# Expert 0's slabs loaded in block 15 without the table, x1 rows of the last stage on a semaphore of their own, copies of the second half placed anew

**Profile.** The page is one execution under the profiler, slowest core; times in us unless marked ns, Lnnn a source line. Parts: engine busy times, 40 slices in busy tenths (PEclk is TensorE's granted clock), DMA queues, the critical chain, the costliest instruction groups (busy, mean ns, idle before and its releaser), DMA issues.

```text
span 4580.2 us, 90882 instructions; the slowest of 8 cores (4464.1 to 4580.2 us)
## 1 busy us (share of the span) xinstructions
PE 4367.6 (95%) x35258; PEld 3292.9 (72%) x35258; DVE 1565.1 (34%) x4258; ACT 1066.9 (23%) x1939; POOL 780.1 (17%) x841
## 2 busy tenths in 40 slices
PE   3999999999899799999999999999999999999997
PEld 2777877777677577777777777777777766677765
DVE  6677677676200000000000000000000356545656
ACT  3344344342112112222222222222122111111111
POOL 0000000000232222222222222222222000000000
PEclk7999999999999899999999999999999999989999
DMA  9888989872984958237382717171113745555444
GB/s 159 158 154 143 150 154 158 134 147 75 186 133 96 179 95 187 68 90 174 78 185 69 194 56 199 51 203 44 35 37 123 243 153 160 165 184 178 156 162 158
DMA packets 177488, 626.61 MB, mean 137 GB/s; under 512 B 81744, under 2 KB 82000, under 8 KB 134736
## 3 DMA queue, kind: packets, MB, share of 16 engines
q0 software_dynamic: 117168, 354.23, 41.3%
q1 hardware_dynamic: 59904, 266.59, 16.9%
HBM read 1512.33 MB, written 262.67 MB: 388 GB/s over the span
## 4 chain that ended last, share of the span: by engine, by line
PE 70%; DVE 15%; DMA 8%; issue 4%; ACT 1%; another core or an unknown queue 1%; DVEq 1%; SPq 0%; ACTq 0%; POOL 0%; POOLq 0%
PE ps L313 48%; PE ps L337 19%; DMA fx<-x_d 6%; DVE st L679 2%; DVE fy L942 2%; PE ps L362 2%; DVE fy L932 2%; DVE st L944 1%; DVE frb L965 1%; DMA wdn<-wdn_d,wix 1%; DVE rsm L574 1%; DVE rsm L572 1%; DVE ln L576 1%; DVE st L646 1%
## 5 line engine op out<-in xcount | busy, mean ns | idle before, releaser
L313 PE MATMUL ps<-xT,wgu 128*128 128x256 bf16 x24992 | 2796.8, 274 | 77.6 <-DMA wgu<-wgu_in,wix 49.1
L313 PEld LDWEIGHTS ps<-xT,wgu 128*128 128x128 bf16 x24992 | 2451.7, 98 | 392.0 <-issue 84.5
L337 PE MATMUL ps<-wdn,act 128*128 128x512 bf16 x6248 | 1412.8, 381 | 23.0 <-DVE fy L942 14.4
L337 PEld LDWEIGHTS ps<-wdn,act 128*128 128x128 bf16 x6248 | 600.2, 98 | 701.2 <-issue 65.7
L603 DVE TENSOR_TENSOR act<-sil,ps 128x256 bf16<-128x256 f32 x605 | 253.3, 420 | 2399.7 <-ACT sil L457 2399.7
L457 ACT ACTIVATE sil<-ps 128x256 f32<-128x256 f32 x605 | 230.4, 383 | 1744.0 <-PE ps L313 1709.9
L1114 POOL DMA_INDIRECT wgu<-wgu_in,wix x429 | 424.1, 989 | 1213.5 <-PE ps L313 971.8
L486 ACT ACTIVATE ys<-ps 128x512 f32<-128x512 f32 x440 | 261.1, 594 | 336.6 <-PE ps L337 297.9
L495 ACT ACTIVATE xT<-ps 128x1024 bf16<-128x1024 bf16 x220 | 225.0, 1024 | 356.1 <-PE ps L362 356.1
L1118 POOL DMA_INDIRECT wdn<-wdn_d,wix x156 | 154.1, 988 | 660.5 <-PE ps L337 657.6
L514 ACT ACTIVATE fra<-fx,ln 128x2048 f32<-128x2048 bf16 x32 | 64.1, 2002 | 486.1 <-DVE ln L956 486.1
(11 more groups left out here) (137 smaller groups left out, 1618.8 us busy)
## 6 DMA issues: line engine op xcount, KB each, us to landing
yr_d<-ys SPq DMA_DIRECT2D x156, 512.0 KB, 2.7
wdn_d<-wdn_in POOLq DMA_DIRECT2D x32, 1408.0 KB, 37.7
ysh_d<-ys SPq DMA_DIRECT2D x64, 512.0 KB, 4.6
fy<-ysh_d SPq DMA_DIRECT2D x32, 1024.0 KB, 19.6
out<-frb SPq DMA_DIRECT2D x32, 1024.0 KB, 6.5
xb<-x POOLq DMA_DIRECT2D x32, 512.0 KB, 11.0
x_d<-xb SPq DMA_DIRECT2D x32, 512.0 KB, 5.8
xn_d<-xr SPq DMA_DIRECT2D x32, 512.0 KB, 4.0
```

What stands on the lines that cost most here:

```text
L313: m = t.matmul(bank[:, part * 256:(part + 1) * 256], wgu[i][:, hc * 256 + part * 128: hc * 256 + part * 128 + 128], xT[:, hc * 256:(hc + 1 ...
L337: m = t.matmul(bank[:, :], act[:, fc * 256 + tt * 128: fc * 256 + tt * 128 + 128], wdn[h4][:, fc * 512:(fc + 1) * 512], start=(fc == 0), s ...
```

**Starting point.**

| what | before |
| --- | --- |
| median of 3 runs | 4575.93 us |
| the profiled execution: its own time | 4582.08 us |
| the profiled execution: span of the slowest core (core 3) | 4580.2 us |
| spans of cores 0 to 7 | 4464.1, 4487.3, 4579.8, 4580.2, 4467.0, 4503.0, 4530.0, 4523.7 us |
| TensorE busy, core 3 | 4367.6 us (95%) |
| core 3, first gate-up of block 15 / 16 / 17 starts at | 1137.3 / 1200.6 / 1275.7 us |
| core 3, an undisturbed routed block | 59.2 us |
| core 3, longest wait of TensorE for the slabs of block 22 | 40.6 us, ending at 1614.07 us |
| the same longest wait on core 1, 2, 5, 6, 7 | 22.8, 41.3, 23.5, 37.3, 34.4 us |
| core 3, an undisturbed block of the last stage | 57.4 us |

**Computes.**

```python
x = x + _layernorm(_L0_attn_ref(_layernorm(x)))          # dilated attention, 16 heads, segments of 512
x = x + _layernorm(_L0_ffn_ref(_layernorm(x), gate, gate_up, down, shared_gate_up, shared_down))

def _L0_ffn_ref(x, ...):                                  # 8 experts, F = 1408, top 2, H = 2048
    scores = jax.nn.softmax(x @ gate_weight.T, axis=-1)
    topk_w, topk_idx = jax.lax.top_k(scores, 2)
    gu  = jnp.einsum('th,efh->tef', x, gate_up_weights)
    act = _silu(gu[..., :F]) * gu[..., F:]
    y   = jnp.einsum('tef,te,ehf->th', act, combine, down_weights)
    sgu = x @ shared_gate_up.T                            # shared expert, Fs = 2 * F
    return y + (_silu(sgu[:, :Fs]) * sgu[:, Fs:]) @ shared_down.T
```

**Patch.** In block 15 the direct load `load_zero` fetches expert 0's slabs from `wgu_in` and `wdn_d` without a table. After all 15 of them GpSimd gathers the rows of block 17, waits for the table and issues the 15 table loads of block 16 again; `tb(4)` of routed block 0 is now 1 where its expert is 0, so that these move nothing. TensorE waits in block 16 for both. The gather of block 16's rows moves from slab 3 to slab 8. The four shared down slabs are cast in the first half (3 copies a block), six gate-up slabs after the loads of blocks 17 and 18, and the first five are loaded by block 55 as float32. The x1 rows signal `d_fx`, for which only the residual on ScalarE waits.

```diff
         def w_loads(B):
-            return 1 if B < R0 else (B - R0 + 2 if B < S0 else NR + 2)
+            return 1 if B < R0 else (B - R0 + 3 if B < S0 else NR + 3)
...
             def residual(g, tt):
                 n = 2 * g + tt
                 s.wait_ge(v_ln4, n + 1)
+                s.wait_ge(d_fx[tt], 16 * (g + 1))
...
-                mark(v.memset(tbe[:, 4 * 40: 4 * 40 + 1], 0.0))
+                mark(v.tensor_scalar(tbe[:, 4 * 40: 4 * 40 + 1], tbe[:, 3 * 40: 3 * 40 + 1], 0.0,
+                                     None, op0=ALU.is_equal))
...
                     if c == 0:
-                        v.wait_ge(d_fl[tt], 32 * (g + 1))
+                        v.wait_ge(d_fl[tt], 16 * (g + 1))
...
             def load_second(i):
-                if i < NF:
+                if i < 5:
+                    g.dma_start(wgu[i][:, :],
+                                sgu_in[(NF + i) * 128:(NF + i + 1) * 128, :]).then_inc(d_w[i], 16)
+                elif i < NF:
                     g.dma_start(wgu[i][:, :], sgu_d[i * 128:(i + 1) * 128, :]).then_inc(d_w[i], 16)
...
+            def load_zero(i):
+
+                if i < NF:
+                    g.dma_start(wgu[i][:, :], wgu_in[i * 128:(i + 1) * 128, :]).then_inc(d_w[i], 16)
+                else:
+                    o = (i - NF) * 128
+                    g.dma_start(wdn[i - NF][:, :], wdn_d[o: o + 128, :]).then_inc(d_w[i], 16)
...
-                    for n in range((k - 2) * 32 // 12, (k - 1) * 32 // 12):
-                        cast_down(n)
+                    for n in range(3 * (k - 2), 3 * (k - 1)):
+                        if n < 4 * NE:
+                            cast_down(n)
+                        else:
+                            cast_shared(NF + n - 4 * NE)
+            for i in range(15):
+                if i == 8:
+                    g.wait_ge(v_tix, 1)
+                    for p in range(2):
+                        g.wait_ge(d_xn2[p], 32 * (NG // 2))
+                    fetch_rows(R0)
+                if i == NF:
+                    g.wait_ge(d_wdb, 16 * 4 * NE)
+                slab_free(R0 - 1, i)
+                load_zero(i)
+            fetch_rows(R0 + 1)
             g.wait_ge(v_wix, 1)
-            for j in range(R0, S0):
+            for i in range(15):
+                g.wait_ge(d_w[i], 16 * 2)
+                load_routed(R0, i)
+            for j in range(R0 + 1, S0):
+                if j + 1 < S0:
+                    fetch_rows(j + 1)
                 for i in range(15):
-                    if j == R0 and i == 3:
-                        g.wait_ge(v_tix, 1)
-                        for p in range(2):
-                            g.wait_ge(d_xn2[p], 32 * (NG // 2))
-                        fetch_rows(j)
-                    if i == (10 if j == R0 else 0) and j + 1 < S0:
-                        fetch_rows(j + 1)
-                    if i == NF and j == R0:
-                        g.wait_ge(d_wdb, 16 * 4 * NE)
                     slab_free(j - 1, i)
                     load_routed(j, i)
-                for i in {1: range(4), 2: range(4, 8), 5: range(8, 12),
-                          6: range(12, 15)}.get(j - R0, ()):
+                for i in {1: (5, 6, 7), 2: (8, 9, 10)}.get(j - R0, ()):
                     cast_shared(i)
-            g.wait_ge(d_shb, 16 * 15)
             for i in range(15):
+                if i == 5:
+                    g.wait_ge(d_shb, 16 * 10)
                 slab_free(S0 - 1, i)
                 load_second(i)
...
-                y.dma_start(fx1[tt][:, :], x1_d[n * 128:(n + 1) * 128, :]).then_inc(d_fl[tt], 16)
+                y.dma_start(fx1[tt][:, :], x1_d[n * 128:(n + 1) * 128, :]).then_inc(d_fx[tt], 16)
```

More of the change, by code:

```diff
@@ L217, in build_program @@
         d_fl = [sem(f"d_fl{i}") for i in range(2)]
+        d_fx = [sem(f"d_fx{i}") for i in range(2)]
         d_xtl = sem("d_xtl")
```

**Estimate beforehand.** The prediction took TensorE (95% busy) to bound the kernel, with gains only where it waits. On core 3 it summed 4576 - 42 - 28 + 34 = 4540 us, 8 in 10 between 4508 and 4568.

**Outcome.** The kernel now needs 1.1% less time.

The changed kernel takes 4521.07 us (median of 4 runs, of which three took 4518.2 to 4521.5 us) against 4573.98 us for the kernel before, timed beside it. The ratio is 0.9885, with a 95% interval of 0.9837 to 0.9933: 1.15% faster, about 53 us. Some runs, of the kernel before and of most others here, found a whole die at a lower clock for much of the run and took several per cent longer; one is in the median of 4521.07 us, and every ratio and all times further down leave them out.

A forecast was written before the change was run, and what follows sets the result against it.

The forecast's parts named there:

- the three mechanisms: On cores 2 and 3: block 22's wait gone (about 42 us), last stage freed (about 28), block 16 delayed (34 lost).
- The last stage: Routed sums starting without fx remove most of TensorE's 19.9 and 14.4 us waits for VectorE: about 28 us gained.
- The wait before block 22: Empty loads no longer behind four casting copies: about 42 us gained on cores 2, 3; about 25 on 1, 5.
- Block 16, the first routed one: Empty table loads queue behind direct loads; block 16 starts about 1249 us, block 17 about 1309: 34 us lost, every core.
- -36 us forecast: Core 3's summed change: 42 us and 28 us gained, 34 us lost, from 4576 to 4540 us.
- cores 0 and 4 would get slower and stay below: Cores 0 and 4, at 4464 and 4467 us before, get slower but stay below core 3's forecast 4540 us.

**Why the prediction was right or wrong.**

The forecast was 4540 us, between 4508 and 4568, faster. The kernel took 4521.07 us. The direction held, and so did the three mechanisms. The size of the last stage (blocks 55 to 70) was wrong by more than the whole error, and two waits were not foreseen. That the sum came within 19 us is partly luck, as its misses have opposite signs.

**The main cause of the gain is the semaphore of the x1 rows.** In the last stage VectorE's routed sums waited for `fx`, which they do not read. With nothing but an own semaphore for it, the kernel before fell from 4566.89 us (median of 11 runs) to 4510.15 and 4516.04 us; with the wait put back into the changed kernel it took 4558.88 to 4585.72 us again (ratio to the kernel before 1.0018). The other two parts, the copies placed anew and the direct loads for block 16, cancel each other on the slowest core.

**The last stage: mechanism right, size wrong.** The prediction said that starting the routed sums without x1 ends most of TensorE's waits for VectorE, and gave it 28 us. On core 3 the rest of the last stage after block 55 became 74.0 us shorter. 35 us are the waits themselves, all gone instead of most of them. 30 us are a stretch in which cores 2 and 3 ran at 0.81 of the clock in the profile before; the prediction took them as given and had no term for them. About 3 us are a shorter end behind the last matmul (23 us before, 20 us after); the rest, some 6 us, is not assigned. The 30 us should not be credited to the change: short stretches of 0.81, of 4 to 38 us, appear in profiles of kernels with and without the waits. But the term of 28 us was too small without them as well. Of the 16 other runs of the kernel before whose cores are listed none can hold such a long stretch (mean granted clock of cores 2 and 3 at 0.982 to 0.985, against 0.977 in the profiled run). In the 11 of them on one chip core 3 ended at 4557.1 us in the median, and with the semaphore alone, on that chip, at 4508.2 and 4502.9 us. So on core 3 the waits and the slower matmuls behind them cost some 50 us where the clock does not dip; the 35 us of waiting in the profile are fewer at least in part because TensorE has next to none inside the slow stretch. Over these runs core 3 ended anywhere from 4525 to 4580 us, and a sum built on one profile of one core carries that spread.

**The wait before block 22: right.** Said: the empty loads of that block (it has the expert of the block before it) stood behind four casting copies, 42 us to gain on the slowest cores. Measured: core 3 gains 44.0 us between the starts of blocks 17 and 54, and with the copies moved alone the wait of 40.6 us is gone and the kernel takes 0.9942 of its time, some 26 us less.

**Block 16, the first routed one: right, with one part of it elsewhere.** Said: the direct loads lose 34 us, because the empty table loads queue up behind all the bytes and block 16 starts at 1249 us. Measured: it starts at 1251.3 us, and block 17 36.9 us later than before, 2.4 of which had arisen before. With the old loads put back the kernel took 4478.62 and 4479.43 us in two runs, 42 us less than with the direct ones, and 4511.07 us in a third; with the empty loads left out instead, 4484.56 to 4488.89 us. Of the 45 us of waiting only 30.4 stand before block 16, though: 14.7 us stand in block 15, where the gather of block 16's rows now waits behind eight slabs. The prediction did not look at that gather. It cost nothing in the sum, since the queue's end sets the start of block 16 either way, but it is why early direct loads gain nothing even without the empty ones: block 17 then starts at 1275.7 us, as before.

**Missed: five float32 slabs before block 55.** The prediction had no term for them. They fill the queue ahead of the first gathers of routed results, which land after 30.1 us instead of 16.5, and core 3 loses 13.3 us in block 55 (11.3 us of waiting, the rest slower matmuls behind it). With five bf16 slabs read in their place (so that the weights of the right ones are left out of the result) the wait is gone on all cores, and the kernel took 4506.15 us in its one run.

**The slowest core.** Core 3: -44.0 + 36.9 + 13.3 - 74.0 = -67.8 us, against -36 us forecast: the last stage gave 46 us more than its term, and 13.3 us went at block 55 without one. But the metric is the slowest core, and this is now core 5 at 4520.0 us, 7.6 us above core 3, which brought the result nearer to the forecast. That cores 0 and 4 would get slower and stay below held: 4513.4 and 4509.7 us.

**What to carry to other kernels.**

A DMA that moves nothing still takes its place in the queue: count an "empty" load, and the gather behind a load, with all bytes that were issued ahead of them, and keep casting copies away from blocks in which only empty loads follow. Give every buffer the semaphore of its own reader: waiting for x1 together with `fy`, which landed about 4 us earlier in the profile before, cost some 54 us of 4567, because the last stage repeats it for each of 32 row tiles. In a kernel judged by its slowest core, test each part alone, on all cores: here one part gave all of the gain, and of the two others a gain of 44 us and a loss of 37 us on core 3 cancelled each other.

**What the hardware showed that was not expected.**

**The waits are longest on pairs of cores that end in step.** In the profile before, cores 0 and 1 ended 23 us apart (4464.1 and 4487.3 us) and had no waits for VectorE in the last stage; cores 2 and 3 ended 0.4 us apart and had 29 and 35 us of them. When the wait before block 22 was removed but the wait for `fx` kept, other pairs ended in step and got the waits: in the changed kernel with VectorE made to wait for `fx` again, cores 0 and 1 ended at 4570.3 and 4571.5 us, and VectorE waited 138.3 us for `fx` on core 0, against 69.7 us on core 3 of the same run. In each of the five runs with the copies alone the two slowest cores were a pair ending within 2.1 us of each other (4 and 5 twice, 6 and 7 twice, 0 and 1 once). This may be part of why moving the copies alone brought 0.6%, though the wait it removes is 0.9% of the time. The Trainium skill, "HBM Reference", section "Specifications (TRN2)", says that the two cores of a domain share the bandwidth of their memory. The longer waits of pairs in step fit that; no run here set the offset of a pair on purpose, and waits of equal length would also make two cores end together, so the cause is argued and not shown.

**A clock of 0.81 in pairs.** Besides the two levels, the records show stretches at 0.81 of full speed on both cores of a pair at the same moment: cores 2 and 3 before, for 159 us; 0 and 1 in the kernel with the semaphore alone, three times 4 to 5 us; 2 and 3 once for 5 us in the changed kernel with block 16 loaded as before; 6 and 7 for 38 us, and each of the pairs 0 and 1, 2 and 3 for 5 us, in the changed kernel with the wait for `fx` put back. On core 3 TensorE was busy ahead of the long one (65.8 of 70 us) and within it, and what brings them on stays open. The Trainium skill, "TensorE: Matmul & The Clock Gate", section "Seeing it yourself", tells of a current limit that takes a whole die to 13/16 of the clock once three of its cores run dense matmuls, and holds it there. The figure agrees with the 0.81 of the records; the rest does not, as here all eight cores ran matmuls at a granted clock of 1.00 for nearly all of the span (mean 0.983 to 0.984 in the profile of the changed kernel), and only pairs fell.
